# Nine batches of lag in place of fourteen between a chunk's last counts and its first sums, in a graph network with a gated update

## The chip, the cores and the metric

One core of a Trainium2 chip. The metric is the device time of one execution in microseconds (us). Before the change, three runs gave a median of 664.35 us (663.15 to 664.56).

## The reference, cut to what matters

```python
def step(h, _):                                   # N = 3125 nodes, H = 128 features
    messages = h[col] @ W_msg.T + b_msg           # one message per edge, 103125 edges
    agg = segment_sum(messages, row, num_segments=N)
    gi, gh = agg @ W_ih.T + b_ih, h @ W_hh.T + b_hh
    r, z = sigmoid(i_r + h_r), sigmoid(i_z + h_z)
    n = tanh(i_n + r * h_n)
    return (1.0 - z) * n + z * h, None

h = relu(layernorm(x))
out = x + scan(step, h, length=5)
```

## The kernel before, in words

The segment sum is done as a matrix product: the kernel counts once how many edges lead from each node to each other one, keeps that 3125 x 3125 matrix in on-chip memory as `adj`, and in each of the five steps multiplies the messages by it. The matrix has 25 chunks of 126 rows (`NCH`, `KC`), and its columns come in seven tiles of 504 (`NT`, `TW`, the last 101 wide).

**Counting.** A chunk is counted in 7 batches (`PER`) of 3 blocks of 6 rows; there are 174 batches (`NBAT`). VectorE compares edge keys with an iota and so makes one-hot matrices (`compare`, L593), a round at a time: 4 batches a round up to batch 151, 2 batches a round from batch 152 on, two buffers in turn, so that the compares of a round wait until the batches of the round before last are counted (L602). TensorE multiplies the one-hots (`count_blocks`, L947, 6 matmuls a batch), ScalarE copies a batch's counts from PSUM to a staging buffer (`stage_batch`, L801), and when the 7 batches of chunk k are staged, SyncE issues one DMA transpose that writes chunk k of `adj` (L339; semaphore `adj_turned`).

**First sums.** The first step's product needs chunk k transposed and the messages, which are ready early. So TensorE does most of it between the batches of the counting loop (L987 to L1013): `SUMS` is the list of 288 matmuls (24 chunks, 2 halves of the messages, 6 column tiles), 12 for a chunk, each 504 columns wide (`early_sum`, L980). After the counts of batch b, from batch 36 on (`SUMS_FROM`), up to `QUOTA` = 2 of them are issued, in the list's order, if b is at least 7(k+1) + `LEAD`. The first one of a chunk waits for its transpose. TensorE executes in program order, so that this wait holds up the counts of the next batch.

**Between loop and step.** After the loop TensorE waits until all batches are staged (L1016), then does what is left of `SUMS`, chunk by chunk, and between them the 48 products of the last, narrow column tile (L1022). It reads a flag and branches (L1027, L1048). Then `first_step` adds the last chunk, number 24, to all seven tiles (14 matmuls, L1087), after a wait for that chunk's transpose; ScalarE scales the results (L857), and the gated update and steps two to five follow (L1033 to L1040, L955, L1070).

Of the kernel before, what the change touches and what calls it, by code (L numbers as in the profile page):

```python
# [5 lines left out]
def gnn_gated_recurrent_kernel(nc, x, src, dst, W_msg, b_msg, W_ih, W_hh, b_ih, b_hh, out):  # L6
# [73 lines left out]
    KEYS_AT = {4 * q + 3: g for q, g in KEYS_AFTER.items()}  # L80
    RELU_AT = {b: range(3 * b - 3, min(3 * b, NX)) for b in range(1, (NX + 2) // 3 + 1)}
    W_AT, XT_AT, MSG_AT, SIGNS_AT, NVAL_AT = 8, 8, 16, 30, 33
    SUMS_FROM, LEAD, QUOTA = 36, 14, 2
    EARLY = 6
    HELD_MSGS = 5
    assert KC == GRP * BLK and GRP == PER * BATCH and BATCH * SW[0] <= 512 and len(ROUND_OF) == NBAT
# [1122 lines left out]
```

## Time and profile before

| what | value |
|---|---|
| median of three runs | 664.35 us |
| the profiled execution | 664.03 us, of which its span is 662.2 us |
| TensorE matmul busy | 605.0 us, 91% of the span |
| VectorE busy | 307.7 us, 46% |
| ScalarE busy | 222.5 us, 34% |
| chain that ended last | TensorE 71%, VectorE 20%, ScalarE 4%, issue 3%, DMA 1% |

The span is what the trace covers; 1.8 us of the execution lie around it. VectorE's busy time lies almost wholly ahead of 191 us (the counting), TensorE's all along. PE is TensorE's matmul, PEld its weight load, DVE VectorE, ACT ScalarE, SP SyncE; PEclk 1.00 is TensorE's full clock.

### The profile page before, as it was taken

Reading aid. Unit: us, or ns where it says so; the run is one execution under the profiler, and the core shown is the slowest. Engines: PE = TensorE matmul, PEld = TensorE weight load, DVE = VectorE, ACT = ScalarE, POOL = GpSimd, SP = SyncE. Lnnn points to the kernel's source line nnn. Section 1 sums busy time; section 2 is a strip of 40 time slices with the busy share of each in tenths; the row PEclk is TensorE's granted clock in tenths of the full one; section 3 lists DMA queues with packets and bytes.
Section 4 is the critical chain, followed back from the end, with each engine's and each line's share of the span. In section 5 each row is a group of like instructions: output and inputs, shape, how many; then the busy total and the mean of one; then the engine's idle time right before and its main releaser. Section 6 shows DMA issues by size and latency. Waiting matters only on the chain.

```text
span 662.2 us, 8340 instructions
## 1 busy us (share of the span) xinstructions
PE 605.0 (91%) x3378; PEld 315.6 (48%) x3378; DVE 307.7 (46%) x494; ACT 222.5 (34%) x409; POOL 18.8 (3%) x36
## 2 busy tenths in 40 slices
PE   1278799999899999999999999999999999999994
PEld 0155466555554444444454444454444454444453
DVE  4998899999953750222250222232222223022224
ACT  0399766666635430111141111131111112111111
POOL 2440000000000000000000000000000000000000
PEclk9999899999999999999999999999999999999996
DMA  5148888777770211000031000031000024300001
GB/s 131 46 96 149 154 146 149 136 136 137 141 149 1 48 34 20 1 1 0 1 68 32 0 0 0 0 63 36 0 0 0 0 42 58 97 1 16 17 16 54
DMA packets 124157, 36.01 MB, mean 54 GB/s; under 512 B 115707, under 2 KB 122906, under 8 KB 124124
## 3 DMA queue, kind: packets, MB, share of 16 engines
q1 hardware_dynamic: 123404, 33.94, 26.6%
q0 software_dynamic: 720, 1.61, 0.9%
q8 instruction: 22, 0.36, 0.2%
q14 instruction: 11, 0.09, 0.0%
HBM read 5.28 MB, written 1.60 MB: 10 GB/s over the span
## 4 chain that ended last, share of the span: by engine, by line
PE 71%; DVE 20%; ACT 4%; issue 3%; DMA 1%; DVEq 0%; ACTq 0%
PE ps L1070 40%; DVE adj L593 15%; PE ps L1033 4%; PE ps L1040 4%; PE ps L1034 4%; PE ps L1036 4%; PE ps L1039 4%; PE ps L1037 4%; PE ps L955 4%; PE ps L980 1%; PE ps L947 1%; ACT msgs L801 1%; DVE work L593 1%; DMA adj<-in_dst_dram,adj 1%; DVE adj L578 1%
## 5 line engine op out<-in xcount | busy, mean ns | idle before, releaser
L1070 PE MATMUL ps<-adj,msgs 126*128 126x504 f16 (+2 forms) x1400 | 270.2, 352 | 0.0
L1070 PEld LDWEIGHTS ps<-adj,msgs 126*128 126x128 f16 (+1 forms) x1400 | 127.0, 98 | 143.9 <-issue 12.8
L636 DVE SCALAR_TENSOR_TENSOR work<-ps,cols,work 128x504 f32<-128x504 f32 (+1 forms) x35 | 23.9, 682 | 287.5 <-ACT work L838 286.5
L593 DVE TENSOR_TENSOR adj<-work,adj 128x3072 f16<-128x3072 f16 (+1 forms) x129 | 138.3, 1142 | 4.8 <-PE ps L947 4.7
L848 ACT ACTIVATE work<-ps,cols 128x504 f32<-128x504 f32 (+1 forms) x28 | 17.7, 633 | 282.0 <-PE ps L1040 250.8
L947 PE MATMUL ps<-adj 128*128 128x150 f16 x972 | 82.6, 224 | 21.7 <-DVE adj L593 17.7
L947 PEld LDWEIGHTS ps<-adj 128*128 128x128 f16 x972 | 65.5, 100 | 65.3 <-DVE adj L593 29.2
L980 PE MATMUL ps<-adj,msgs 126*128 126x504 f16 x288 | 84.1, 379 | 0.0
L801 ACT ACTIVATE msgs<-ps 128x450 f16<-128x450 f32 x132 | 71.6, 545 | 35.8 <-PE ps L947 35.6
L642 DVE TENSOR_TENSOR work<-hT,work 128x504 f32<-128x504 f32 (+1 forms) x35 | 21.8, 623 | 29.1 <-ACT work L842 29.1
L955 PE MATMUL ps<-hT,WmT 128*128 128x504 f32 (+1 forms) x70 | 32.8, 551 | 0.0
L1033 PE MATMUL ps<-hT,WhhT 128*128 128x504 f32 (+1 forms) x70 | 32.6, 547 | 0.0
L1036 PE MATMUL ps<-hT,WhhT 128*128 128x504 f32 (+1 forms) x70 | 32.4, 546 | 0.0
L1039 PE MATMUL ps<-hT,WhhT 128*128 128x504 f32 (+1 forms) x70 | 32.4, 546 | 0.0
L842 ACT ACTIVATE work<-work,cols 128x504 f32<-128x504 f32 (+1 forms) x35 | 23.3, 666 | 24.6 <-DVE work L639 24.6
L838 ACT ACTIVATE work<-ps,cols 128x504 f32<-128x504 f32 (+1 forms) x35 | 22.0, 628 | 22.8 <-DVE hT L647 16.2
L801 ACT ACTIVATE adj<-ps 128x450 f16<-128x450 f32 x42 | 23.2, 553 | 11.0 <-PE ps L947 11.0
L1040 PE MATMUL ps<-work,WihT 128*128 128x504 f32 (+1 forms) x58 | 26.4, 537 | 0.0
L1037 PE MATMUL ps<-work,WihT 128*128 128x504 f32 (+1 forms) x58 | 26.4, 537 | 0.0
L1034 PE MATMUL ps<-work,WihT 128*128 128x504 f32 (+1 forms) x58 | 26.3, 536 | 0.0
L840 ACT ACTIVATE work<-ps,cols 128x504 f32<-128x504 f32 (+1 forms) x35 | 22.2, 634 | 11.2 <-PE ps L1040 11.2
L546 DVE SCALAR_TENSOR_TENSOR msgs<-ps,cols,msgs 128x504 f16<-128x504 f32 (+1 forms) x28 | 19.0, 677 | 12.8 <-ACT msgs L733 12.8
(123 smaller groups left out, 368.7 us busy)
## 6 DMA issues: line engine op xcount, KB each, us to landing
msgs<-in_x_dram SPq DMA_DIRECT2D x1, 1512.0 KB
out_dram<-msgs SPq DMA_DIRECT2D x6, 252.0 KB
msgs<-msgs SPq DMA_TRANSPOSE x28, 3.2
adj<-msgs SPq DMA_TRANSPOSE x19, 5.6
adj<-in_L_gnn_W_ih_dram SPq DMA_DIRECT2D x1, 192.0 KB, 3.9
adj<-in_L_gnn_W_hh_dram SPq DMA_DIRECT2D x1, 192.0 KB, 4.8
adj<-in_dst_dram,adj POOLq DMA_INDIRECT x10, 2.7
msgs<-adj SPq DMA_TRANSPOSE x7, 3.2
```

The costliest lines, as they stand in the source:

```text
L593: ins = nc.vector.tensor_tensor(slot[q][:, at:at + rows * width].rearrange("p (t j d) -> p t j d", t=rows, d=2), key.broadcast_to(shape), ...
L801: nc.scalar.activation(to.rearrange("p h (b c) -> p h b c", c=BLK), blkps[b % 2][:, 0:n, :].rearrange("p b (c h) -> p h b c", h=HB), ACT.C ...
L947: last = nc.tensor.matmul(blkps[b % 2][:, i, low:SW[0]], slot[q][:, (r * NS + t) * P:(r * NS + t + 1) * P], slot[q][:, at:at + SW[0] - low ...
L955: return nc.tensor.matmul(ps[:, bank, 0:WIDTH[j]], WmT[:, :], hT[:, TW * j:TW * j + WIDTH[j]], start=True, stop=final, skip_group_check=no ...
L980: last = nc.tensor.matmul(acc0[j][:, 0:TW], msgs[0:ROWS[k], mpart(0, k, part):mpart(0, k, part) + H], adj[0:ROWS[k], k * RS + TW * j:k * R ...
L1033: nc.tensor.matmul(psR[:, 0:w], WhhT[:, 0, :], h, start=True, stop=False)
L1034: nc.tensor.matmul(psR[:, 0:w], WihT[:, 0, :], src_agg, start=False, stop=True).then_inc(r_summed, 1)
L1036: nc.tensor.matmul(psH[:, 0:w], WhhT[:, 2, :], h, start=True, stop=True)
L1037: nc.tensor.matmul(psI[:, 0:w], WihT[:, 2, :], src_agg, start=True, stop=True).then_inc(n_summed, 1)
L1039: nc.tensor.matmul(psZ[:, 0:w], WhhT[:, 1, :], h, start=True, stop=False)
L1040: nc.tensor.matmul(psZ[:, 0:w], WihT[:, 1, :], src_agg, start=False, stop=True).then_inc(z_summed, 1)
L1070: last = nc.tensor.matmul(bank[:, 0:w], msgs[0:ROWS[k], mpart(0, k, part):mpart(0, k, part) + H], adj[0:ROWS[k], k * RS + TW * j:k * RS + ...
```

## The change

One constant: the lag `LEAD` goes from 14 batches to 9. Nothing is added or removed; sums are issued after other batches than before, in the same order. A batch is half of a round in the last stretch of the counting, hence "half batches" in the title of the change.

```diff
-    SUMS_FROM, LEAD, QUOTA = 36, 14, 2
+    SUMS_FROM, LEAD, QUOTA = 36, 9, 2
```

The condition that reads it (L1011) is `if summed < len(SUMS) and b >= PER * (SUMS[summed][0] + 1) + LEAD`.

## Rows read from the trace of the kernel before

**Rows 1.** Busy time of each engine in four stretches: PE, PEld, DVE, ACT, POOL, clock, DMA.

```profile
100.00:120.00 20.00, 18.98 (x192) 11.87 (x190) 20.00 (x19) 13.14 (x24) 0.00 (x0) 1.00 0.85 148
157.00:193.00 36.00, 31.77 (x325) 19.75 (x325) 32.91 (x46) 22.53 (x42) 0.00 (x0) 1.00 0.74 139
193.00:203.00 10.00, 10.00 (x87) 5.94 (x86) 0.00 (x0) 2.15 (x5) 0.00 (x0) 1.00 0.44 84
203.00:647.00 444.00, 444.00 (x1854) 210.54 (x1853) 125.72 (x197) 95.03 (x159) 0.69 (x7) 1.00 0.10 20
```

**Rows 2.** Chain that ended last, in order of time: start, length, what.

```profile
146.67 2.97 DVE adj L593 x3
...
192.32 0.43 ACT msgs L801
...
192.88 2.14 PE ps L1022 x44
195.02 2.55 PE ps L980 x12
...
197.66 2.55 PE ps L980 x12
```

**Rows 3.** Timeline of PE, 167 to 203 us: start, length, instructions, idle time before.

```profile
167.02 0.50 PE L947 MATMUL ps<-adj 128*128 128x150 f16 x6 [0.17 <-DVE adj L593]
...
168.54 0.87 PE L947 MATMUL ps<-adj 128*128 128x150 f16 x12
...
176.99 0.50 PE L947 MATMUL ps<-work 128*128 128x150 f16 x6
...
187.71 0.50 PE L947 MATMUL ps<-work 128*128 128x150 f16 x6 [0.53 <-DVE work L593]
...
189.84 0.59 PE L980 MATMUL ps<-adj,msgs 126*128 126x504 f16 x2
...
200.14 2.81 PE L1087 MATMUL ps<-adj,msgs 101*128 101x504 f16 x14
```

**Rows 4.** Transposes of chunks 20, 22 and 24 as SP issued them.

```profile
169.69 3.76 SPq L339 DMA_TRANSPOSE adj<-msgs  x1
...
181.66 3.85 SPq L339 DMA_TRANSPOSE adj<-msgs  x1
...
192.82 3.77 SPq L339 DMA_TRANSPOSE adj<-msgs  x1
```

**Rows 5.** L339, issue to landing: all 25; from 145.5 us on; chunk 24; 116.5 us; 140.1 us; 104.9 us.

```profile
DMA to landing us min/median/max: 5.6/5.7/7.4
...
DMA to landing us min/median/max: 5.6/5.6/5.7
...
DMA to landing us min/median/max: 5.6/5.6/5.6
...
DMA to landing us min/median/max: 7.4/7.4/7.4
...
DMA to landing us min/median/max: 7.2/7.2/7.2
...
DMA to landing us min/median/max: 6.5/6.5/6.5
```

**Rows 6.** Instruction DMA, 0.2 us windows from 199.2, 121.8, 145.2, 108.0, 133.5: packets, MB, share.

```profile
q8 instruction: 1, 0.02, 29.9%
...
q8 instruction: 1, 0.02, 29.8%
...
q8 instruction: 1, 0.02, 27.5%
...
q8 instruction: 1, 0.02, 30.2%
...
q8 instruction: 1, 0.02, 39.9%
```

**Rows 7.** The flag's load on PE's sequencer: duration in ns, when.

```profile
L1027 PEldq TENSOR_LOAD <-cols x1: 787/787/787, 197.0 to 197.0; - x1
```

## Prediction, made before the changed kernel was run

> **What bounds the kernel now.** I first read the busy time by stretches. While the kernel counts, VectorE is full: 20.00 of 20 us at 100 to 120 us, TensorE 18.98 [rows 1]. From 193 us on TensorE is full, 10.00 of 10 and then 444.00 of 444 us [rows 1]. So whatever brings the start of that stretch forward by a microsecond brings the end forward by one, and TensorE time saved ahead of 193 us is worth nothing by itself. The chain of waits says the same: compares of L593 one behind another in the counting, then the last staging copy, 192.32 to 192.75, and from 192.88 an unbroken line of matmuls: 44 narrow ones, 12 sums of chunk 22, two narrow ones, 12 sums of chunk 23 [rows 2], two narrow ones, and chunk 24's 14 at 200.14 [rows 3]. All TensorE matmuls run at clock 1.00 there [rows 1].
>
> Two things thus meet at 200.14: TensorE's own queue, and the transpose of chunk 24, issued at 192.82 [rows 4] and landed 5.6 us later [rows 5], at 198.42. The queue is the later one, by 200.14 - 198.42 = 1.72 us.
>
> **Which sums move.** A sum goes behind batch b if b is at least 7(k+1) + LEAD, and no more than two go behind each batch. From batch 36 on, the quota alone puts chunk k's twelve behind batches 36+6k to 41+6k. With 14 the lag rule is the later one from chunk 16 on (batch 133), and one batch in seven carries no sums: 132, 139, 146, 153, 160 and 167 have none. With 9 the quota holds up to chunk 20 (batches 156 to 161), and only 162 and 169 have none. Four more batches with two sums are eight sums more inside the loop: 272 of 288 in place of 264. Left for the time after the loop are 16 in place of 24: four of chunk 22 and the twelve of chunk 23. Nothing changes ahead of batch 132, at about 157 us.
>
> **What the eight cost inside the loop: nothing.** A batch takes 0.33 us of counts and 2 x 0.21 of sums. A round of four with all its sums leaves TensorE 0.17 us idle (at 167.02 [rows 3]) and VectorE at 20.00 of 20 [rows 1], and such rounds are the rule up to batch 131. After a batch without sums (the twelve counting matmuls in a row at 168.54) the idle time is longer, 0.53 us at 187.71 behind batch 167 [rows 3]. In the stretch of 157 to 193 us TensorE is busy 31.77 of 36 us [rows 1], so that 4.2 us are free for 1.70. The cover is VectorE's compares; without it the 1.70 us would lie on the path. Batches 170 to 173, the last ones, carry two sums each with either constant, so that the last compare, the last copy and the issue at 192.82 stay where they are.
>
> **What they cost after it.** Twelve sums take 2.55 us [rows 2], one 0.2125 us; eight fewer are 1.70 us. TensorE then stands before chunk 24 at 200.14 - 1.70 = 198.44.
>
> **Waits that move earlier.** Chunk 20 has the smallest margin: its sums follow batch 156, counted at 176.99, so at 177.32; its transpose is issued at 169.69 [rows 4], 7.6 us before. Chunk 22 is next: behind batch 170, at 189.84 [rows 3], 8.2 us after the issue at 181.66 [rows 4]. Both are longer than the longest landing of all 25 transposes, 7.4 us [rows 5]. Chunk 23, issued about 187.8, is needed at about 196. These I cost at nothing. Behind such a wait stand the next batch's counts, the staging copy, and the compares two rounds on.
>
> **The wait for chunk 24** is what is late next, and it decides how much of the 1.70 us is kept. TensorE starts 0.13 us after what releases it (copy ended 192.75, matmul at 192.88 [rows 2]). With a landing after 5.6 us it starts at 198.42 + 0.13 = 198.55: 1.59 us kept. By the page "DMA: Bandwidth & Descriptors" of the Trainium skill, section "Latency and other measured facts", a DMA transpose moves 261 GB/s and, with the fixed 2 us of "Anatomy of one DMA", these 0.82 MB would land after about 5.1 us (an estimate), and all of 1.70 would be kept; the row of 5.6 decides.
>
> But 5.6 us is not what every transpose took: those issued at 104.9, 116.5 and 140.1 took 6.5, 7.4 and 7.2 [rows 5]. I looked for what else moved then. In each case one 16 KB packet of instructions began 3.1, 5.3 and 5.1 us after the issue (windows from 108.0, 121.8 and 145.2 [rows 6]); a share of about 30% of 16 engines in 0.2 us is 0.96 us of one engine. Seven such fetches began between 0.3 and 5.4 us after an issue in this trace, and five of these transposes landed late; that of 128.5 us, with a fetch 5.0 us on (window from 133.5 [rows 6]), was not late. From 145.5 us on none of those that landed is [rows 5].
>
> The fetches are TensorE's own: they come every 12 us or so, in which TensorE issues some 230 loads and matmuls and no other engine over 20. One begins at 199.2 to 199.4 [rows 6], 0.8 us behind chunk 24's landing, so harmless. It belongs to a fixed place in TensorE's instructions, and the sequencer runs a fixed stretch ahead of the matmuls: it reads the flag at 197.0 [rows 7], 3.1 us before the matmuls behind it start. Moved forward by 1.70 us with them, the fetch begins at 197.6, 4.8 us after the issue, inside the stretch in which fetches delayed landings. What that costs is bounded by the rows: 5.6 us (no delay, 1.59 us kept) and 7.4 us, by which TensorE starts at 200.22 + 0.13 = 200.35, 0.2 us later than now. I take 6.5 us, the row whose fetch also began while data still moved: landing 199.32, start 199.45, 0.69 us kept.
>
> **The sum.** In the profiled execution (664.03 us): 0 in the loop, -1.70 behind it, +1.01 of new wait (0.11 if the landing is on time, 1.9 at worst) = -0.69, so 663.3; its own time lies 0.3 below the median, and against the median of 664.35 this is 663.7. About 0.2%, 1.3 us, is what a measurement of this kernel can tell from no change.
>
> **The rivals.**
> 1. *The landing stays at 5.6 us.* For it: eight of eight from 146 us on; two fetches of seven did no harm. Against it: the fetch moves. Then 1.59 us are kept: 662.8.
> 2. *The instruction fetch delays the landing* (my forecast, 6.5 us; up to 7.4). The page named above, section "Queues, rings and completion order", says that a DMA engine takes turns between its queues a whole packet at a time and that the increment which tells of completion lands only after that engine's earlier writes on all queues. By that rule the trace's late landings behind a fetch are as expected. Time 663.7, or 664.6 at the far end.
> 3. *Slower: a moved sum waits inside the loop.* Chunk 22's first sum stands in front of the counts of batches 171 to 173. If its transpose takes longer than 8.2 us (chunk 20's: 7.6 us, and then what slack is left until VectorE waits), each further microsecond delays the last copy, the issue of chunk 24 and all that follows, one for one. At 10.5 us, 2.3 us would be lost and 0.7 kept: 666.0. Against it: none of 25 took over 7.4 [rows 5], and a fetch has added 1.8 at most.
> 4. *The change does nothing,* because the quota already sets the order: true up to chunk 15, not after; the count above leaves eight sums. A fetch at the worst place would give the same time, 664.4.
>
> **How the numbers follow.** Rival 1 has 0.36, case 2 has 0.50 (a fetch within the landing has delayed it five times in seven, and I am not sure that it shifts in full), rival 3 has 0.06, rival 4 and what I do not see 0.08. Rival 1 passes the 1.3 us bound by 0.3, so a measurement may call it either way: three quarters of it, and a little of case 2, make 0.31 for faster. Slower is rival 3 and a sliver of case 2's far end: 0.07. The rest, 0.62, is within 0.2%. The range reaches from rival 1 with 0.4 us of scatter (662.3) to case 2's far end with as little (664.8).
>
> **What would show it right or wrong.** L1022 before the sums of chunk 22 is unchanged and followed by 4 + 12 sums in place of 12 + 12; the issue of chunk 24's transpose stays near 192.8; VectorE's compares end at the same time, near 191. Chunk 24's first matmul (L1087) shows idle time ahead of it, ended by the DMA: 0.1 us (rival 1) or about 1 us (case 2), and the landing reads 5.6 or 6.5. An instruction packet begins near 197.6. The forecast is wrong if that wait is missing and 1.6 us or more are gained, if the issue moved, or if a sum in the loop waits for `adj`.

## The result, and the profile after

The changed kernel takes 661.76 us (median of six runs, 661.2 to 662.13), the one before 664.61 (663.15 to 665.69): ratio 0.9959, interval 0.9948 to 0.9970, 2.85 us less. A second comparison gave 661.82 against 664.53 (0.9961, 0.9948 to 0.9973). That is beyond the range of the prediction, which began at 662.3, and more than the 1.70 us that the eight sums are worth. A few runs below fell into a slow state (683 to 1650 us); medians and ratios leave them out.

Of the profiled execution (661.76 us, span 659.9) first the busy time by stretches, with the columns of [rows 1]:

```profile
157.00:194.00 37.00, 34.27 (x339) 20.81 (x337) 34.11 (x48) 23.50 (x44) 0.00 (x0) 1.00 0.79 142
194.00:203.00 9.00, 8.91 (x80) 5.51 (x81) 0.00 (x0) 2.59 (x6) 0.00 (x0) 1.00 0.49 94
203.00:647.00 444.00, 444.00 (x1857) 210.75 (x1856) 126.15 (x198) 94.61 (x160) 0.69 (x7) 1.00 0.10 20
```

The free time of TensorE in the last of the counting has shrunk from 4.2 of 36 us to 2.7 of 37; that is where the eight sums went. Behind 203 us TensorE is full in both, though VectorE works there too (125.72 of its 307.7 us before [rows 1]). The chain of waits after the loop (start, length, what):

```profile
193.53 0.43 ACT msgs L801
...
194.09 2.14 PE ps L1022 x44
196.23 0.85 PE ps L980 x4
197.08 0.09 PE ps L1022 x2
197.17 2.55 PE ps L980 x12
```

Four sums of chunk 22 in place of the twelve of [rows 2]. Then the timeline of TensorE at chunk 24, the transpose of that chunk as SyncE issued it, and its time to landing:

```profile
199.69 2.81 PE L1087 MATMUL ps<-adj,msgs 101*128 101x504 f16 x14
```

```profile
194.03 3.75 SPq L339 DMA_TRANSPOSE adj<-msgs  x1
```

```profile
DMA to landing us min/median/max: 5.6/5.6/5.6
```

From the issue to the first matmul of chunk 24 it was 200.14 - 192.82 = 7.32 us [rows 3, 4]; it is 199.69 - 194.03 = 5.66. So 1.66 us were gained here, and chunk 24 landed on time, at 199.6, just as TensorE's queue ran out: the timeline shows no idle time ahead of it, and of the 1.70 us only 0.04 are missing.

But the issue itself came at 194.03, 1.21 us later than before, and the end 2.3 us earlier. Two stretches that the change does not touch explain this, one in front and one at the end. The front first: the transpose of chunk 5, issued ahead of every moved sum, already came 1.21 us later (before, then after):

```profile
81.30 3.73 SPq L339 DMA_TRANSPOSE adj<-adj  x1
```

```profile
82.51 3.75 SPq L339 DMA_TRANSPOSE adj<-adj  x1
```

From there to the issue of chunk 24 it is 192.82 - 81.30 = 111.52 us before and 194.03 - 82.51 = 111.52 after. So the eight sums cost the loop nothing. The busy time of both executions, first of the kernel before, then of the changed one (clock in the third column from the right):

```profile
75.00:80.00 5.00, 5.00 (x40) 3.34 (x40) 3.78 (x4) 2.41 (x6) 0.00 (x0) 0.69 0.86 164
651.50:656.50 5.00, 3.60 (x16) 3.38 (x16) 1.85 (x5) 0.96 (x3) 0.00 (x0) 0.50 0.38 103
```

```profile
75.00:80.00 5.00, 4.90 (x30) 3.05 (x29) 3.46 (x3) 2.49 (x5) 0.00 (x0) 0.50 0.78 147
651.50:656.50 5.00, 2.30 (x17) 1.97 (x17) 2.41 (x8) 0.99 (x3) 0.00 (x0) 1.00 0.40 108
```

At 75 to 80 us, ahead of every moved sum, TensorE ran at the lower of its two levels (1.2 GHz, 0.50) for the whole stretch after the change and for part of it before: this goes with the later issue. At the end it is the other way round. TensorE idles for 3.2 us while the last wide gates are computed, and then has 4 transposes and 12 narrow products to do. Before the change they ran at 0.50, after it at 1.00. The same transposes in both timelines, before and after:

```profile
652.12 1.09 PE L1044 MATMUL ps<-ident,hT 128*126 128x128 f32 x4 [3.24 <-DVE msgs L682]
...
657.32 0.54 PE L1044 MATMUL ps<-ident,hT 128*101 128x128 f32 x1 [1.60 <-DVE hT L647]
```

```profile
651.68 0.63 PE L1044 MATMUL ps<-ident,hT 128*126 128x128 f32 x4 [3.25 <-DVE msgs L682]
...
655.27 0.35 PE L1044 MATMUL ps<-ident,hT 128*101 128x128 f32 x1 [1.64 <-DVE hT L647]
```

From the first to the last of them it is 5.20 us before and 3.59 after, 1.6 us; from chunk 24's first matmul to the end of the span 662.2 - 200.14 = 462.1 and 659.9 - 199.69 = 460.2 us. The sum of the profiled pair is +1.2 (front) - 1.7 (queue) - 1.8 (end) = -2.3 us of span. One execution each does not say whether the 1.2 and the 1.8 are luck; that was the question for the runs.

### The profile page after: what moved, and what is told of

The parts are those of the page before. It is cut to its first block, busy times and chain, and to the rows that moved or that the text cites. A ratio compares the mean times of both kernels' runs of the same rounds, so it can differ in the third digit from the quotient of the medians.

```text
span 659.9 us, 8340 instructions
## 1 busy us (share of the span) xinstructions
PE 605.1 (92%) x3378; PEld 315.6 (48%) x3378; DVE 307.8 (47%) x494; ACT 222.8 (34%) x409; POOL 18.8 (3%) x36
## 4 chain that ended last, share of the span: by engine, by line
PE 72%; DVE 20%; ACT 4%; issue 3%; DMA 1%; DVEq 0%; ACTq 0%
PE ps L1070 40%; DVE adj L593 15%; PE ps L1033 4%; PE ps L1040 4%; PE ps L1034 4%; PE ps L1036 4%; PE ps L1037 4%; PE ps L1039 4%; PE ps L955 4%; PE ps L947 1%; PE ps L980 1%; ACT msgs L801 1%; DVE work L593 1%; DMA adj<-in_dst_dram,adj 1%; DVE adj L578 1%
## 5 line engine op out<-in xcount | busy, mean ns | idle before, releaser
L947 PE MATMUL ps<-adj 128*128 128x150 f16 x972 | 84.1, 226 | 19.6 <-DVE adj L593 16.6
L947 PEld LDWEIGHTS ps<-adj 128*128 128x128 f16 x972 | 67.0, 101 | 63.9 <-DVE adj L593 27.9
```

The lines of the kernel that those rows point to most:

```text
L947: last = nc.tensor.matmul(blkps[b % 2][:, i, low:SW[0]], slot[q][:, (r * NS + t) * P:(r * NS + t + 1) * P], slot[q][:, at:at + SW[0] - low ...
```

## The experiments

**The same two kernels again.** No edit.

> The kernel before, unchanged, run and profiled once more. Theory A (the 2.85 us are 1.7 us of queue that the eight sums leave plus low-clock stretches that fell differently in the profiled runs): time within 0.2% of before, issue of chunk 24's transpose to its first matmul 7.3 us again, but the low-clock stretches at 73 to 80 us and in the tail need not lie where they lay. Theory B (the lag itself moves the clock in the tail): the low clock starts in the tail before TensorE's last products, near 651 us, again.

> The changed kernel, unchanged, run and profiled once more. Both theories: ratio 0.996 (0.995 to 0.997), 5.6 to 5.7 us from the issue of chunk 24's transpose to its first matmul if the landing is on time, up to 7.4 if an instruction fetch delays it. Theory A: the tail's low clock falls at another place in this profile than in the first one, some of the time. Theory B: the tail runs at full clock again, first matmul of chunk 24 to the end 460.3 us against 462.1 of before.

Lag 14: 664.55 us (662.17 to 665.91), ratio 1.0002 (0.9988 to 1.0015). Lag 9: 661.82, as told above. The profiles repeat the first ones: in the tail the clock was low for lag 14 and full for lag 9, in this order:

```profile
651.50:656.50 5.00, 3.60 (x16) 3.38 (x16) 2.41 (x5) 0.44 (x2) 0.00 (x0) 0.51 0.36 99
```

```profile
651.50:656.50 5.00, 2.30 (x17) 1.97 (x17) 2.42 (x8) 0.99 (x3) 0.00 (x0) 1.00 0.38 105
```

So the place of the low clock at the end did not wander between these pairs, as theory A had allowed. The time from chunk 24's first matmul to the end of the span is 462.0 and 460.2 us, as before. From the issue to that matmul it is 7.32 and 5.74 us.

The rest of the pair is not quite the same. Chunk 5's transpose was issued at 81.49 with lag 14 and at 82.43 with lag 9, 0.94 us later. And from there to chunk 24's issue lag 14 took 111.99 us, not 111.52; lag 9 took 111.54. The profile shows why: the transpose of chunk 20 landed 7.3 us after its issue, ScalarE's copy into the same staging buffer waited for it (L798), and the counts waited for ScalarE. First the piece of the chain that ended last, then the counts in TensorE's timeline:

```profile
169.88 7.27 DMA adj<-msgs
```

```profile
177.93 0.49 PE L947 MATMUL ps<-work 128*128 128x150 f16 x6 [0.84 <-ACT msgs L801]
```

So a late landing can cost inside the loop as well, by the buffer and not by a sum. In five of the fourteen profiles of this document such a wait, behind chunk 19, 20 or 22 landing after 7.3 us, costs the loop 0.2 to 0.5 us: two with lag 14, and three with lag 9, all three with spare matmuls in front.

**Spare matmuls in TensorE's idle time, at 70 to 73 us and near the end.** They write to a PSUM bank that nothing reads.

```diff
+                if b in (NVAL_AT - 1, NVAL_AT):
+                    for _ in range(1 + b - NVAL_AT + 1):
+                        nc.tensor.matmul(ps[:, 3, 0:TW], WmT[:, :], hT[:, 0:TW], start=True, stop=True)
...
+                def keep_busy(n):
+                    for _ in range(n):
+                        nc.tensor.matmul(psX[:, 0:TW], adj[0:KC, 0:P], adj[0:KC, 0:TW], start=True, stop=True)
...
                 aggregate(NT - 1, 12, NCH)
+                keep_busy(12)
...
                 gru(STEPS * NT - 1, NT - 1)
+                keep_busy(6)
```

> Lag 14 with spare matmuls that nothing reads in TensorE's idle stretches at 70 to 73 us (three) and near the end (twelve and six). Theory A and B: the clock stays at its full level in both stretches, the tail is 1.8 us shorter than in the profile of before, and the front up to 1.7 us: ratio 0.995 to 0.998. If the spare matmuls are in the way of something, it is 1.0 or above.

> Lag 9 with the same spare matmuls. Theory A: with the clock the same in both, lag 9 is faster than lag 14 by the queue alone, 1.6 to 1.7 us, so 0.9975 of the busy kernel with lag 14, not 0.9957. Theory B, or a gain that the trace has not shown: the difference between the two busy kernels is 2.3 us or more.

Lag 14 with them 661.04 us (ratio 0.9950, 0.9933 to 0.9967), lag 9 with them 660.88 (0.9949, 0.9932 to 0.9965): the clock stays full through both stretches, and the two are within 0.2 us. That fits neither theory as it was written, and the profile of the second one says why. The timeline of TensorE at chunk 24, and the landing:

```profile
197.08 0.25 PE L1025 MATMUL ps<-adj,msgs 126*128 126x101 f16 x2
198.79 1.54 PE L1090 MATMUL ps<-adj,msgs 101*128 101x504 f16 x8 [1.45 <-DMA adj<-msgs]
```

```profile
DMA to landing us min/median/max: 7.2/7.2/7.2
```

The sums are done 1.45 us before chunk 24 is there: it landed after 7.2 us, with an instruction packet that began at 196.7 to 196.9, 5.2 us after the issue at 191.55. With lag 14 the landing was as late and hidden by the queue, so that the first matmul came 7.32 us after the issue there and 7.24 here. This is case 2 of the prediction at its far end.

**Spare matmuls near the end alone, at four lags.** The front is that of the kernel before. The lag is 14, 9, 11 and 6; the diff shows that of 9. Two kernels of this group answer the question of the clock, two that of the queue.

```diff
-    SUMS_FROM, LEAD, QUOTA = 36, 14, 2
+    SUMS_FROM, LEAD, QUOTA = 36, 9, 2
...
                 aggregate(NT - 1, 12, NCH)
+                keep_busy(12)
...
                 gru(STEPS * NT - 1, NT - 1)
+                keep_busy(6)
```

> Lag 14 with the spare matmuls near the end alone (twelve and six); nothing is added ahead of the end. Theory A (in lag 14 the low clock lies over TensorE's last products and costs 1.8 us; in lag 9 it mostly begins after them): 1.5 to 1.8 us faster than before, 662.7 to 663.0, and the scatter of the runs is smaller. Theory B (the clock at the end has no part in the 2.7 us): as before, 664.5. Issue of chunk 24's transpose to its first matmul 7.28 us in both.

> Lag 9 with the same spare matmuls near the end alone. Theory A: 0 to 0.5 us faster than lag 9 without them (661.3 to 661.8), since its last products mostly ran at full clock; 1.2 to 1.7 us faster than lag 14 with them, which is what the queue alone gives, with 5.66 us from issue to first matmul. Theory B: 2.3 us or more faster than lag 14 with them. If an instruction fetch delays the landing (7.2 us as in the kernels with spare matmuls in front), the two are within 0.3 us.

> Lag 11 with the same spare matmuls at the end: 20 sums are left after the loop, four fewer than with lag 14. Queue theory: 4 x 0.2125 = 0.85 us from lag 14, so 6.43 us from issue to first matmul, no idle time there, and half of what lag 9 gains. If it is not the queue that sets the gain, it is 0 or all of it.

> Lag 6 with the same spare matmuls at the end: 12 sums left, four fewer than with lag 9, so the queue alone would be done 0.85 us earlier. Landing theory: chunk 24's landing is the floor: 5.65 to 5.75 us from issue to first matmul as with lag 9, with 0.8 us of idle time ahead of L1087, and the same time as lag 9 within 0.2 us. If the queue alone set it: 0.85 us faster. If a sum now waits in the loop (chunk 22's comes 6.4 us after its issue): the issue comes later and the time is that of lag 9 or above.

| lag | median us | ratio to before | interval | issue at | issue to first matmul | first matmul to end |
|---|---|---|---|---|---|---|
| 14 | 663.09 | 0.9969 | 0.9957 to 0.9981 | 193.76 | 7.3 us | 460.2 us |
| 11 | 661.74 | 0.9953 | 0.9940 to 0.9967 | 192.80 | 6.5 us | 460.2 us |
| 9 | 661.58 | 0.9944 | 0.9930 to 0.9957 | 193.84 | 5.7 us | 460.3 us |
| 6 | 661.68 | 0.9948 | 0.9934 to 0.9961 | 193.81 | 5.7 us, 0.73 of it idle | 460.2 us |

The kernel before had a median of 665.13 us in these runs. The spare matmuls alone are worth 0.0031 of it, 2.0 us, to lag 14. At lag 9 they are worth 0.0015 to 0.0017 by the ratios and 0.2 us by the medians, less than the intervals can tell from nothing. The profiles tell it apart: the spare matmuls take the last column from 462.1 to 460.2 us with lag 14, and leave it at 460.2 to 460.3 with lag 9. Between lag 14 and lag 9, both with them, are 1.5 us: the queue's gain and no more. Lag 11 has the expected half of the queue left over. Its median, though, is 1.35 us below that of lag 14 and not 0.85, which the intervals can't tell apart. In its profile the issue came 1.0 us earlier than in the others. 0.25 of that lies in the loop: around 170 us, as the rounds shrink, TensorE's work is on the chain that ended last, and with lag 11 batch 150 carries no sums there:

```profile
172.30 0.73 PE ps L947 x12
```

With lag 6 the queue is done another 0.85 us earlier and gains nothing, since the landing is now the floor:

```profile
198.49 0.25 PE L1022 MATMUL ps<-adj,msgs 126*128 126x101 f16 x2
199.47 2.81 PE L1087 MATMUL ps<-adj,msgs 101*128 101x504 f16 x14 [0.73 <-DMA adj<-msgs]
```

**The end moved in time.** Eight spare matmuls between the last sums and the flag, no others.

```diff
             last.then_inc(chunk_summed, 1)
+            for _ in range(8):
+                nc.tensor.matmul(ps[:, 5, 0:TW], adj[0:KC, 0:P], adj[0:KC, 0:TW], start=True, stop=True)
             fast = pe.value_load(flag[0:1, 0:1], min_val=0, max_val=1)
```

> Lag 9, with eight spare matmuls of 504 columns between the last sums and the flag: TensorE's queue ahead of chunk 24 is as long again as with lag 14, so the queue's gain is gone. Queue theory: 7.3 us from issue to first matmul, and the first step starts as with lag 14. Clock: if it is where the last products lie in time that sets their clock, the low clock comes before them again and the time is 664.2 to 664.9; if it is something else in which the two kernels differ, 663.2 to 663.7.

> Lag 14 with the same eight spare matmuls: all that follows comes 1.7 us later, 9.0 us from issue to first matmul. Without any part of the clock: 664.5 + 1.7 = 666.2. If the place in time of the last products sets their clock, another shift of 1.7 us may bring them out of the low clock: 664.4; the tail's first low clock in the trace tells.

Lag 9 with them took 664.26 us (ratio 0.9994, 0.9980 to 1.0009): all of the 2.7 us is gone, though only 1.7 us of work was put back. In its profile it is 7.3 us from the issue to the first matmul, and 462.0 from there to the end. Its busy time at the end shows the low clock again:

```profile
648.00:653.00 5.00, 1.76 (x32) 1.62 (x30) 3.83 (x6) 1.63 (x3) 0.00 (x0) 0.94 0.21 55
653.00:658.00 5.00, 3.46 (x16) 3.21 (x16) 2.07 (x6) 0.96 (x3) 0.00 (x0) 0.50 0.38 105
```

Lag 14 with them took 665.82 (1.0020, 1.0009 to 1.0032), 1.2 us more; the interval, 0.6 to 2.1 us, doesn't rule out the 1.7 that were added. In its profile the last part took 461.6 us, half a microsecond less than before, half in and half out of the low clock:

```profile
653.00:658.00 5.00, 3.41 (x16) 3.19 (x16) 2.08 (x5) 0.95 (x3) 0.00 (x0) 0.66 0.37 103
658.00:663.00 5.00, 0.35 (x1) 0.16 (x1) 1.09 (x4) 0.01 (x1) 0.00 (x0) 0.80 0.06 17
```

So what the last products cost hangs on when they come, and a shift of 1.7 us is enough to change it.

**The instruction fetch moved.** Narrow spare matmuls in TensorE's idle time at 69 to 72 us, beside those near the end, with lag 9: none and 12 in the first kernel, which the diff shows, 20 and 35 in the second, behind batches 32 and 33.

```diff
+                if b in (NVAL_AT - 1, NVAL_AT):
+                    for _ in range(0 if b < NVAL_AT else 12):
+                        nc.tensor.matmul(ps[:, 3, 0:32], iota[:, 0:P], iota[:, 0:32], start=True, stop=True)
```

> Lag 9 with the spare matmuls near the end and twelve narrow ones in TensorE's idle time at 71 us, 24 instructions: the instruction fetch that began 5.2 us after the issue of chunk 24's transpose is to begin about 1.1 us earlier, while the data still moves. Fetch theory (case 2 of the prediction): landing after 6.3 to 6.6 us, issue to first matmul 6.4 to 6.7, and the time 0.8 us above lag 9 with the spare matmuls at the end alone (661.6). If a fetch has no part in late landings: 5.6 and the same time.

> The same with 55 narrow matmuls in front (20 and 35), 110 instructions: the fetch is to begin about 5 us earlier, about when the transpose is issued and before its data moves. Fetch theory: landing on time, 5.6 us. They may also keep the clock up at 71 to 78 us, which would bring the issue from about 193.8 to 192.0 and the time to 659.5 to 660; if they don't, 661.6; if they hold up the counting, above that.

The first took 662.56 us (0.9975, 0.9964 to 0.9987) where lag 9 without them had 0.9944. Some 0.4 us of it lie outside the span, 2.0 to 2.5 us in its runs where the other kernels have 1.8 or 1.9; the rest is in the profile. Issue, landing and TensorE's timeline:

```profile
193.38 3.75 SPq L339 DMA_TRANSPOSE adj<-msgs  x1
```

```profile
DMA to landing us min/median/max: 7.2/7.2/7.2
```

```profile
198.91 0.25 PE L1025 MATMUL ps<-adj,msgs 126*128 126x101 f16 x2
200.61 1.75 PE L1090 MATMUL ps<-adj,msgs 101*128 101x504 f16 x9 [1.45 <-DMA adj<-msgs]
```

The landing was late, as expected, and the details were not as expected: the fetch did not move against the issue. It began at 198.5 to 198.7, 5.2 us after it, just as in the profile without the narrow matmuls (199.0 to 199.2, landing on time), and the landing was late by 1.6 us, not by 0.9. So this run does not show the fetch as the cause. In the second kernel the fetch began 1.2 us after the issue at 192.09 and the landing took 5.8:

```profile
197.91 2.39 PE L1090 MATMUL ps<-adj,msgs 101*128 101x504 f16 x12
```

No idle time ahead of it, and the clock stayed full in front; this profiled execution took 659.97 us. But its runs scatter from there to 662.49, median 661.52 (0.9958, 0.9943 to 0.9974).

No version beats lag 9 beyond the intervals; lag 9 with the spare matmuls at the end has the lowest ratio, 0.9944.

## Why the prediction was wrong

- **Eight sums leave the time after the loop, 1.70 us:** right. The chain has 4 + 12 sums, and with lag 11 half of it was gone from the queue.
- **Nothing in the loop pays for it:** right. No sum waits for `adj`, and from chunk 5's issue to chunk 24's it is 111.52 us in both. But the chain there is not of compares alone, as the prediction read it: TensorE's counts and sums are on it from 170.38 to 173.17 and from 189.49 to 192.30 before, so that sums there are not free (0.25 us for one batch's, by lag 11). The issue did not stay near 192.8 either: it moved by 1.21 us, all of it from the front.
- **The landing of chunk 24 is what is late next:** right as a mechanism. Lag 6 shows it as 0.73 us of idle time ended by the DMA. The estimate of 5.1 us by the Trainium skill's "DMA: Bandwidth & Descriptors" took its fixed 2 us from a section on DMAs that GpSimd issues, whereas SyncE issues this one; it took 5.6. For the landing in time the start was worked out as 5.73 us after the issue; it was 5.66. The sign asked for, 0.1 us of idle time ahead of L1087 with lag 9, is not in the timeline.
- **The landing takes 6.5 us, "-1.70 behind it, +1.01 of new wait":** wrong, the first step that failed. It took 5.6, and the new wait was 0.04 us. The fetch was to move forward with the queue in full, to 4.8 us after the issue. It did not: it began 0.9 us ahead of chunk 24's first matmul before and 0.5 ahead after, in the 0.2 us from 199.2, 5.2 us after the issue. There it may or may not go with a late landing: 5.6 us here, 7.2 to 7.3 in five kernels with spare matmuls. Rival 1 was the case that came, 662.8. That 5.6 came and not 7.2 may be luck; four of the profiles with a fetch 5.0 to 5.2 us after the issue have it.
- **The end follows one for one** ("brings the end forward by one"): wrong, the second step, and the one that put the time out of the range. It holds for TensorE's full stretch (444.00 of 444 us in both) but not for the last 10 us. There the products came at full clock after the change and at half before, 1.8 us in the profiles; spare matmuls there took 2.0 us off lag 14 and made its end as short as lag 9's; and pushing lag 9's end back by 1.7 us brought all of the old time back. The profile before showed its 0.50 at 651.5 us, and the prediction called the clock 1.00 from a stretch that ends at 647.
- **Together:** by the ratios the queue is worth 0.0025 (the two lags with spare matmuls at the end), 1.7 us, and 0.9 to 1.2 of the 2.6 to 2.85 us are left. The end's 1.8 us are more than that, since a later start eats part of them: in the two pairs of profiles chunk 24's issue came 1.2 and 0.5 us later with lag 9.

What stays open is why the low clock keeps its place so well. In both profiles of lag 14 it begins near 651.5, in both of lag 9 not before 656. The front goes with the lag too, though nothing in it differs: without spare matmuls in front, chunk 5's transpose is issued at 81.3 to 81.8 us in all five profiles with lag 14 or 11, and at 82.0 to 82.5 in all five with lag 9 or 6. Runs of the unchanged kernel are of two kinds: in the last comparison six of 32 had a mean clock of 0.992 or more and took 662.2 to 663.2 us, the others 0.986 to 0.990 and 664.1 to 666.3. That these six escaped the low clock at the end is argued, since they were not profiled. The Trainium skill ("TensorE: Matmul & The Clock Gate", "The HAM clock gate (the "warmup" mystery)") says that the gate's counting runs on by itself and is not set anew when a kernel starts; that idle times of 3.24 and 3.25 us ended at different clocks agrees with it, but no run here shows what ties the place of the low clock to the lag. Nor is it known why of two landings with a fetch 5.2 us after the issue one is late and the other is not; that the fetch is the cause is argued from their coming together. The one profile in which it was moved well away, to 1.2 us after the issue, with its landing after 5.8 us, fits that, and is one profile.

## What to carry to other kernels

Work taken off the full engine ahead of a long full stretch is worth its own length until the next arrival, here a transpose 5.65 us after its issue; a lag shorter than that buys nothing. Then look at the ends: where an engine idles for some microseconds and has a last few products to do, the clock it finds there can be worth more than the change, and a few spare matmuls in the idle time show how much. Stretches ahead of the change are to be compared as well: here they hid up to 1.2 us of the gain. Before a change of a few microseconds is credited, put the same length of spare work back in another place and see whether the time comes back by just that.

## What was not expected of the hardware

- An idle time of 3.24 us was followed by products at 0.50, one of 3.25 us, otherwise the same, by products at 1.00. The length of the idle time alone did not set the clock.
- A DMA transpose of 0.82 MB landed after 5.6 to 5.7 us in most cases. For chunk 24 it was 7.2 to 7.3 us in five of the kernels with spare matmuls, each time with a 16 KB instruction packet beginning 5.2 to 5.3 us after the issue. In four other profiles such a packet began 5.0 to 5.2 us after it, and the landing was on time. Twelve narrow matmuls at 71 us, 120 us ahead, went with a change from the one to the other.
